# Attention in 512-query halves, with the value products of two key tiles in one block

## The diff under test

The order of a group becomes: query half (512 queries) outside, key tiles inside. A period p is eight score tiles (two key tiles, four heads), followed by the value products of the period before as one block of eight float32 matmuls of 512 queries. One PSUM bank holds the value sums of a half in place of two, and the exponentials are held for two periods. The four banks 4 to 7 are two pairs for side uses. A "max" use covers 1024 keys now: two matmuls into two banks and one VectorE reduction over both, which also negates; there are 32 per group. Side uses stand before score tiles 0, 0, 3 and 5 of each period. A "turn" and an "out" cover half of the queries and two banks. The output of a row is projected in the first group of the next row; in the last group, the first half is projected while the second is in work.

```diff
-SLOTS = 3
-MAXES = 2 * G4 * QT
-AHEAD = 14
+PAIRS_KT = 2
+PAIRS_G = 2 * KT // PAIRS_KT
+PTILES = PAIRS_KT * G4
+HALF_P = PAIRS_G // 2
+SLOTS = 2 * G4 * KT // 2
+RING = 4 // PAIRS_KT
+BEFORE_TILE = (0, 0, 3, 5)
+MAXES = G4 * QT
+AHEAD = 7
 SCORES = (0, 1, 2)
-SIDE = (3, 7, 6)
+PVB = 3
+SIDE = (4, 6)
...
 def side_stream(g, first, last):
+    seq = [] if last and g == NG - 1 else [("max", n, 1) for n in range(AHEAD, MAXES)] + [("neg",)]
     if not (last and g >= NG - 2):
+        seq = seq[:-1] + [("max", 0, 2), ("max", 1, 2)] + seq[-1:] + [("max", n, 2) for n in range(2, AHEAD)]
+    extra = {}
+    if not (first and g == 0):
+        extra[6] = ("norm", 1)
+    extra[22] = ("norm", 0)
     if g == 0 and not first:
+        extra |= {2: ("turn", 0), 8: ("out", 0), 12: ("turn", 1), 17: ("out", 1)}
+    if last and g == NG - 1:
+        extra |= {25: ("turn", 0), 29: ("out", 0)}
+    out = []
+    pace = max(1.0, len(seq) / SLOTS)
     at = 0
+    for slot in range(SLOTS):
+        upto = min(len(seq), int(pace * (slot + 1) + 1e-6))
+        out.append(([extra[slot]] if slot in extra else []) + seq[at:upto])
+        at = upto
...
# ScalarE
+            def outputs(number, half):
+                act.wait_ge(s["pv_ready"], (number + 1) * HALF_P)
+                nc.scalar.activation(pvs[:, half, :], PS[:, PVB, :], ACT.Copy).then_inc(s["pv_done"], 1)
...
+                    for p in range(PAIRS_G):
+                        if not (first and g == 0 and p < RING):
+                            act.wait_ge(s["pv_ready"], n * PAIRS_G + p - RING + 1)
+                        for i in range(PTILES):
+                            tile = p * PTILES + i
+                            act.wait_ge(s["sc_ready"], n * TILES + tile + 1)
+                            nc.scalar.activation(expP[:, p % RING * PAIRS_KT + i // G4, i % G4, :], PS[:, score_bank(g, tile), :],
                                                  ACT.Exp, scale=SCALE).then_inc(s["exp_done"], 1)
+                            if p % HALF_P == 1 and i == 1 and not (first and g == 0 and p == 1):
...
+                                outputs(2 * n + p // HALF_P - 1, (p // HALF_P + 1) % 2)
...
# VectorE
+            def max_into(which, n, bank):
+                return nc.vector.tensor_reduce(nmax[:, which, n], PS[:, bank:bank + 2, :].rearrange("p b k -> p (b k)"),
+                                               AX.X, ALU.max, negate=True)
...
# TensorE
+            def side_use(u, count, bank, g, n, done):
+                pe.wait_ge(s["side_done"], done)
                 if u[0] == "max":
                     q, k = (qkb[(g + u[2]) % NG][0:KROWS, o, :, :] for o in range(2))
+                    j, qt = divmod(u[1], QT)
+                    for half in range(2):
+                        ins = mm(PS[:, bank + half, :], q[:, j, qt * P:(qt + 1) * P], k[:, j, half * 512:(half + 1) * 512], start=True, stop=True)
...
                 elif u[0] == "norm":
+                    pe.wait_ge(s["pv_done"], 2 * n + 1 if u[1] == 0 else 2 * n)
...
+            def values(g, n, p, first):
+                pe.wait_ge(s["exp_done"], n * TILES + (p + 1) * PTILES)
...
+                for i in range(PTILES):
+                    kt, j = p % HALF_P * PAIRS_KT + i // G4, i % G4
+                    ins = mm(PS[LO * j:LO * j + VW, PVB, :], Vg[:, g % 2, kt, j, :], expP[:, p % RING * PAIRS_KT + i // G4, j, :],
+                             start=kt == 0, stop=kt == KT - 1)
+                ins.then_inc(s["pv_ready"], 1)
...
+                    for p in range(PAIRS_G):
+                        for i in range(PTILES):
...
+                            for slot in [p * len(BEFORE_TILE) + m for m, at_tile in enumerate(BEFORE_TILE) if at_tile == i]:
+                                for u in stream[slot]:
...
+                                    side_use(u, use, side_bank(first, k), g, n, use if flat[at] == source else use - 1)
...
+                            elif not (first and g == 0 and tile < 3):
+                                pe.wait_ge(s["exp_done"], number - 2)
+                            mm(PS[:, score_bank(g, tile), :], qkb[g][0:AUG, 1, j, kt * P:(kt + 1) * P],
+                               qkb[g][0:AUG, 0, j, half * 512:(half + 1) * 512], start=True, stop=True).then_inc(s["sc_ready"], 1)
+                        if p > 0:
+                            values(g, n, p - 1, first and g == 0)
+                        elif not (first and g == 0):
+                            values((g - 1) % NG, n - 1, PAIRS_G - 1, False)
...
-tail_uses = [("norm", 0), ("norm", 1)] + [("turn", n) for n in range(4)] + [("out", n) for n in range(4)]
+tail_uses = [("norm", 1), ("turn", 1), ("out", 1)]
```

More of the change, by code:

```diff
@@ L33 @@
 KT = S // P
-HALVES = 2 * G4 * KT
+TILES = 2 * G4 * KT
 QT = S // P
@@ L127, in uses @@
 def uses(first, last):
-    return [sum(len(p) for st in side_stream(g, first, last) for p in st) for g in range(NG)]
+    return [sum(len(p) for p in side_stream(g, first, last)) for g in range(NG)]
 def program(nc, x, wdq, wdkv, wuq, wqr, wkr, wuk, wuv, wo, cols, buv, bo, gate, fc1, b1, fc2, b2, const,
@@ L283, in program, with score_bank @@
         PER_EXPERT = MAXES // E
-        def score_bank(g, st, half):
-            return SCORES[(g * HALVES + st * 2 + half) % 3]
+        def score_bank(g, tile):
+            return SCORES[(g * TILES + tile) % 3]
         lead_uses = [("max", 0, 2), ("max", 1, 2), ("neg",)] + [("max", n, 2) for n in range(2, AHEAD)]
@@ L332, in _ @@
             sp.sem_inc(s["stored"], 2)
+            sp.sem_inc(s["out_out"], 16)
             first = 3 * P + LO + 1
@@ L440, in _, with load_base @@
             load_aug(0, MAXES + 3)
+            def load_base(b):
+                sp.dma_start(accb, acc[bass.ds(b * S, S), :].rearrange("(t p) d -> p t d", p=P)).then_inc(s["accb_in"], 16)
             def attend_row(b, first, last):
@@ L444, in attend_row @@
                     if g == 0 and not first:
-                        sp.dma_start(accb, acc[bass.ds((b - 1) * S, S), :].rearrange("(t p) d -> p t d", p=P)).then_inc(s["accb_in"], 16)
-                    if g == 2 and not first:
-                        sp.wait_ge(s["side_done"], side_base(b) + before_group(2, first, last))
+                        load_base(b - 1)
+                    if g == 1 and not first:
+                        sp.wait_ge(s["side_done"], side_base(b) + at_use(("out", 1), 0, first, last))
                         sp.dma_start(out[bass.ds((b - 1) * S, S), :].rearrange("(t p) d -> p t d", p=P), outs).then_inc(s["out_out"], 16)
+                    if g == 2 and last:
+                        load_base(b)
                     if not (last and g == NG - 1):
-                        load_aug((g + 1) % NG, side_base(b) + at_neg(g, first, last))
-                    if g == 3 and not first:
-                        sp.wait_ge(s["out_out"], b * 16)
+                        load_aug((g + 1) % NG, side_base(b) + at_use(("neg",), g, first, last))
                     if not last:
-                        sp.wait_ge(s["sc_ready"], (b * NG + g + 1) * HALVES)
+                        sp.wait_ge(s["sc_ready"], (b * NG + g + 1) * TILES)
                         load_qk(b + 1, g)
@@ L720, in attend_row @@
                     n = b * NG + g
[L721 to L730, removed]
-                                                 ACT.Exp, scale=SCALE).then_inc(s["exp_done"], 1)
-                        if not (first and g == 0) and st in (2, 4):
-                            outputs(n, st // 2 - 1)
+                    for p in range(PAIRS_G):
[5 more added lines that the diff above has]
+                            nc.scalar.activation(expP[:, p % RING * PAIRS_KT + i // G4, i % G4, :], PS[:, score_bank(g, tile), :],
+                                                 ACT.Exp, scale=SCALE).then_inc(s["exp_done"], 1)
+                            if p % HALF_P == 1 and i == 1 and not (first and g == 0 and p == 1):
+                                if first and g == 0:
+                                    for c in range(2):
+                                        act.wait_ge(s[f"o_out{c}"], 64 * E // 2)
+                                outputs(2 * n + p // HALF_P - 1, (p // HALF_P + 1) % 2)
             attend_row(0, True, False)
@@ L738, in _ @@
             attend_row(B - 1, False, True)
-            for half in range(2):
-                outputs(B * NG, half)
+            outputs(2 * B * NG - 1, 1)
         @block.vector
@@ L958, in run_side @@
                     if u[0] == "max":
[L959 to L964, removed]
+                        max_into((g + u[2]) % 2, slice(u[1], u[1] + 1), bank).then_inc(s["side_done"], 1)
                     elif u[0] == "neg":
@@ L972, in run_side @@
                     elif u[0] == "norm":
-                        half, pg = u[1], (g - 1) % NG
+                        half = u[1]
+                        pg = g if half == 0 else (g - 1) % NG
+                        if row is None:
```

(111 more changed lines are left out.)

102 lines of the change are left out of this document (24 added, 78 removed).

## What the kernel has to compute

```python
# x: (4, 1024, 256); xn = layernorm(x); 16 heads of 16
attn = softmax(einsum('bhqd,bhkd->bhqk', query, key) / scale)
out = einsum('bhqk,bhkd->bhqd', attn, value)        # -> (4, 1024, 256)
return x + (out @ Wo_w + Wo_b) + moe(xn)            # moe: 8 experts, 512 tokens each
```

## Where the time went without the edit

| | before |
|---|---|
| median of 3 runs | 1321.34 us (1321.24 to 1322.84) |
| profiled execution, its own time | 1320.56 us |
| its span in the trace | 1318.7 us |
| busy share of the span | TensorE 95%, VectorE 70%, ScalarE 52%, GpSimd 22% |
| the same from 700 to 900 us, in attention | TensorE 197.1, VectorE 169.5, ScalarE 133.0 of 200 us |
| TensorE's granted clock from 460 to 1290 us | 0.99 to 1.00 of full speed |
| from one row's output projection to the next row's (chain) | 750.76, 965.86, 1174.65 us: 215.1 and 208.7 us |
| chain of waits: where it is made of VectorE at the start of attention | 488.71 us, 3.60 us |
| last group: chain goes over to ScalarE | 1256 to 1270 us |

### One profiled run, no edit

How to read it: one execution, slowest core, us unless ns; L and a number is a source line. 1 busy time by engine, 2 the same in 40 slices (tenths; PEclk the granted TensorE clock), 3 DMA queues, 4 the chain that set the end, 5 groups by cost and what they waited for, 6 DMA issues and landing times.

```text
span 1318.7 us, 23738 instructions
## 1 busy us (share of the span) xinstructions
PE 1248.4 (95%) x8022; PEld 522.7 (40%) x8022; DVE 928.1 (70%) x1805; ACT 691.9 (52%) x1221; POOL 285.3 (22%) x211
## 2 busy tenths in 40 slices
PE   4799968999999999999999999999999999999998
PEld 1244445666666652323323433323243332342324
DVE  7698983332222268888898788887979889879812
ACT  3523321311111127776776667775657677656795
POOL 6658866534333220000001000001000000100010
PEclk9899977999999999999999999998999999999999
DMA  8713344666533210311313304203022022100010
GB/s 255 234 37 108 99 96 129 201 163 150 139 91 90 52 19 10 49 32 19 50 28 55 50 2 81 50 3 83 16 35 72 12 49 57 26 2 2 33 34 33
DMA packets 78068, 90.57 MB, mean 69 GB/s; under 512 B 14344, under 2 KB 62472, under 8 KB 77832
## 3 DMA queue, kind: packets, MB, share of 16 engines
q1 hardware_dynamic: 71816, 80.63, 25.0%
q0 software_dynamic: 6144, 8.52, 3.4%
HBM read 59.11 MB, written 29.49 MB: 67 GB/s over the span
## 4 chain that ended last, share of the span: by engine, by line
PE 75%; DVE 9%; issue 6%; POOL 6%; DMA 2%; ACT 1%; DVEq 0%; SPq 0%; POOLq 0%; ACTq 0%
PE PS L1293 21%; PE PS L1200 19%; PE PS L1318 16%; PE PS L1266 8%; POOL acc L600 3%; PE PS L1217 2%; PE PS L1249 2%; DVE qkbuf L852 1%; DMA arena<-table,idx 1%; DVE qkbuf L849 1%; PE PS L1208 1%; POOL arena L560 1%; PE PS L1177 1%; PE PS L1112 1%; DVE stat L761 1%
## 5 line engine op out<-in xcount | busy, mean ns | idle before, releaser
L730 ACT ACTIVATE expP<-PS 128x512 f32<-128x512 f32 x1024 | 555.4, 595 | 262.4 <-PE PS L1318 261.9
L960 DVE TENSOR_REDUCE marks<-PS 128x1 f32<-128x512 f32 x960 | 626.2, 688 | 75.1 <-PE PS L1200 73.9
L1293 PE MATMUL PS<-expP,Vg 128*17 128x256 f32 x4096 | 321.2, 386 | 0.1
L1200 PE MATMUL PS<-arena 96*128 96x512 bf16 x512 | 190.8, 384 | 0.0
L1200 PE MATMUL PS<-qkbuf 96*128 96x512 bf16 x448 | 169.2, 386 | 5.2 <-issue 2.9
L1318 PE MATMUL PS<-qkbuf 99*128 99x512 bf16 x512 | 153.8, 381 | 0.0
L1318 PE MATMUL PS<-arena 99*128 99x512 bf16 x512 | 153.4, 380 | 0.0
L1293 PEld LDWEIGHTS PS<-expP,Vg 128*17 128x17 f32 x4096 | 68.2, 95 | 209.5 <-issue 204.7
L698 ACT ACTIVATE arena<-PS,arena 128x512 f32<-128x512 f32 x64 | 43.9, 687 | 194.5 <-PE PS L1249 194.5
L551 POOL COPY Vg<-V 128x544 f32 (+1 forms) x16 | 10.8, 713 | 521.1 <-PE PS L1293 521.1
L1249 PE MATMUL PS<-arena,expP 128*128 128x512 f32 x256 | 119.2, 592 | 1.9 <-DVE arena L994 1.7
(11 more groups left out here) (137 smaller groups left out, 1013.9 us busy)
## 6 DMA issues: line engine op xcount, KB each, us to landing
expP<-fc SPq DMA_DIRECT2D x16, 1024.0 KB, 7.6
qk<-arena SPq DMA_DIRECT2D x96, 128.0 KB, 2.3
qkbuf<-qk SPq DMA_DIRECT2D x112, 64.0 KB
arena<-qk SPq DMA_DIRECT2D x112, 64.0 KB
qkbuf<-x SPq DMA_DIRECT2D x8, 512.0 KB, 4.8
acc<-arena SPq DMA_DIRECT2D x8, 512.0 KB, 3.6
table<-arena SPq DMA_DIRECT2D x8, 512.0 KB, 4.0
arena<-acc SPq DMA_DIRECT2D x4, 1024.0 KB, 9.9
```

Of the source, the lines that this page charges most:

```text
L730: nc.scalar.activation(expP[:, kt % 2, j, half * 512:(half + 1) * 512], PS[:, score_bank(g, st, half), :], ACT.Exp, scale=SCALE).then_inc( ...
L960: nc.vector.tensor_reduce(hmax[:, which, u[1]:u[1] + 1], PS[:, bank, :], AX.X, ALU.max).then_inc(s["side_done"], 1)
L1200: ins = mm(PS[:, bank, :], q[:, j, qt * P:(qt + 1) * P], k[:, j, half * 512:(half + 1) * 512], start=True, stop=True)
L1293: ins = mm(PS[LO * j:LO * j + VW, 4 + half, q0:q0 + 256], Vg[:, g % 2, kt, j, :], expP[:, kt % 2, j, quarter * 256:(quarter + 1) * 256], s ...
```

## Forecast, written ahead of the run

TensorE was taken to bound attention before the change, with waits in the new order: +5 us for periods, some 50 for extra uses against about 37 hidden before, about 4 and 2 saved at the ends; 1334 us, within 1285 to 1360.

## On the chip

Slower: a run takes 6.0% more time than it did.

The changed kernel takes 1399.59 us (1397.7 to 1405.8) against 1321.29 us: 1.0603 times as long, interval 1.0566 to 1.0641. It is slower by 78 us, and the prediction (1334 us, at most 1360) is far too low.

The account below looks back on a forecast made before the run.

Parts of the forecast that it names:

- +5 us for the periods: Ordinary periods of eight score tiles: 6.1 to 6.2 us each against 6.12 for four old steps, over 120 periods.
- +50 for the extra uses: Periods with extra side uses: a norm costs about 1.3 us, 30 times; a 33rd use per group about 1 us.
- -37 for extras hidden in the old order: Set against the extra uses' some 50 us: about 37 us said to be hidden in the old rows.
- -6 at the two ends of attention: Savings: half of the tail's projection, about 4 us of 7.16, and 2 us at the start.
- Long blocks save entries and exits: Value products on TensorE: entering and leaving a block costs about 0.2 us, paid 512 times before and 128 after.
- two loops of equal length: Within a period: VectorE's reductions over two pairs of banks and ScalarE's exponentials over three banks each give 6.1 to 6.2 us.
- about 1295 for 5.8: Strongest way to a time not slower: waits overlap more than thought, the period falls to 5.8 us, kernel about 1295 us.
- Each "norm" waits for ScalarE's copy and then holds a pair of banks: Periods with a norm: the wait and the held pair cost about 1.3 us, 30 times.

## Review

### Why the prediction was wrong

The main cause of the 78 us: side uses, score tiles and value blocks go through TensorE in one program order, and the new order makes it wait for VectorE and ScalarE. In an ordinary period of eight score tiles the waits (0.40 and 0.26 us) cancel what the long value block saves (0.7 us): 6.13 us against 6.12. The periods with an extra use then have no slack: 1.56 us more for each "norm" (the transposes and the division by the row sum), 1.1 us more where a 33rd use stands on 32 places. Moving the side uses alone, to before every second score tile, brought the kernel from 1399.6 to 1343.0 us, and a plain group (one without an output projection) from 53.2 to 50.0 us, what it had taken before the change. With VectorE's reductions halved as well, which leaves out half of the keys, the kernel took 1317.9 us.

The forecast of 1334 us was a small difference of large terms: +5 us for the periods, +50 for the extra uses, -37 for extras hidden in the old order, -6 at the two ends of attention.

- *Long blocks save entries and exits.* Right. From the last bf16 matmul to the next, the value products of two key tiles took 2.6 us in four quarters, 2.2 in two blocks and 1.95 in one. The Trainium skill ("TensorEngine Tiling (Array Packing)", section "Key Properties") says that changing the tiling mode drains TensorE. The traces are in keeping with it (a quarter needs 0.66 us with entry and exit and streams for about 0.43), but no run separated the drain from the weight loads.
- *The period stays at 6.1 to 6.2 us, because two loops of equal length close it:* side uses wait for VectorE's reductions over two pairs of banks, score tiles for ScalarE's exponentials over three banks. Right, and shown by runs. With maxima over half of the keys, VectorE's loop was gone and the period stayed at 6.13 us; with the uses spread, it fell to 5.87; with both, to 5.69. But a period of 5.87 us came with a kernel of 1343.0 us, where the prediction had put about 1295 for 5.8: the rest of its sum was wrong.
- *Extra uses cost 50 us, of which 37 were hidden in the old order too.* This step failed, in the 37. A plain group of the new order has 4.2 us of extras (2 x 1.56 + 1.1), somewhat over the 3.6 that was forecast. But the old group had only 1.0 us (49.98 against 32 steps of 1.53), some 15 us in 15 groups, so about 22 us too much were set against the new cost. The prediction doesn't work the 37 us out; the only row ahead of it that can give such a figure is the distance between two output projections (208.8 us, 13 more than 128 steps of 1.53), and that holds the projection's own work. In the 13 groups ahead of the last two, ordinary and projecting alike, the kernel lost 45 us, not counting a wait of 14 us that is told below, where 18 had been forecast for all groups; spreading the side uses gave 46 back.
- *Each "norm" waits for ScalarE's copy and then holds a pair of banks, about 1.3 us.* Right in kind, 1.56 measured. With the copy moved into ScalarE's idle time, the norm's period fell from 7.69 to 7.22 us and the kernel by 14 us; the remaining 1.1 us belong to one more use between two pairs of banks.
- *Projecting in the first group of the next row was put at nothing.* The rows to which the output is added (the addend) were loaded at the start of that same group, and TensorE stood 4.03 and 8.08 us for them in two of three rows, then ran at the lower clock for a while. With the load moved forward, these two groups lost 13.8 us and the kernel 19.
- *The two ends of attention were forecast to gain 6 us, 4 of them at the end of the kernel.* This failed too. The tail did get shorter by 2.6 us (from the start of ScalarE's first copy of the last value sums to the end of the span, 15.5 before and 12.9 after), but the last two groups grew by 19.3 us. In the last group, which has no maxima, the old order kept ScalarE busy without a break; in the new one ScalarE waited 1.24 us behind each value block, and eight score tiles took 5.26 us against 4.36. Three value blocks of these two groups, at a lower granted clock (0.72 to 0.88 over their stretches), took 4.2 us more, and the first half of the last projection stood in the same order. With the side uses spread, these two groups took 91.0 us in place of 99.7; how the rest divides is read from the traces, and no run took it apart. At the start, attention reached its first copy of value sums 3.3 us later, not 2 sooner.

So against a forecast of +12 us stand 45 in the groups with extras (18 forecast), 14 for the addend (nothing), 17 at the end (-4) and 3 at the start (-2). The forecast had the mechanism of the period and missed the places where it has no slack. The direction was right for its reason, the waits: all the large terms that were wrong made the forecast too low.

### What to carry to other kernels

In an in-order engine a longer block is worth its saved entries only if the other engines have work queued through it and none of their results is needed just behind it; price each loop (buffers, consumer's time, hand-over) before and after, since shortening one of two equal loops shows nothing. Before setting old extras against new ones, measure them in an ordinary stretch of the old trace, not across a stretch that holds other work. When work is moved earlier, look at when its inputs are loaded.

### What the runs showed that was not expected

Two loops were equal almost to what the trace can show: halving VectorE's operation (1218 to 688 ns) left the period at 6.13 us to the hundredth in the first row, and took it from 6.09 to 6.06 us in the third. And waits of 4 and 8 us for a neighbour cost more than themselves: the granted clock was 0.72 from 718 to 724 us and 0.56 from 1176 to 1184 us, and in these stretches score tiles started 0.43 us apart and not 0.22.
